# Splitting the causal attention's scores and exps anew between the expert units and the attention steps

### What does this kernel compute?

```python
xn = layernorm(x)
Q, K, V = heads(xn @ qw), heads(xn @ kw), heads(xn @ vw)     # 16 heads of 16
score = rope(Q) @ rope(K).T / 16 - 1e10 * (1 - tril)
attn = softmax(score) @ V
out_a = merge(attn) @ ow

combine = topk8_weights(sigmoid(l2norm(xn) @ l2norm(gate_w).T))
h = silu(xn @ w_gate[e]) * (xn @ w_up[e])                    # e of 16, and shared
out_f = sum_e combine[:, e] * (h @ w_down[e]) + shared
return x + out_a + out_f
```

### What does the change do?

- The first pass has two visits in each of units 3 to 8, the second of them after half of a down group (which is split in two), and ends at unit 10. Its order of tiles is new.
- The second pass takes four heads at a time in all of the banks 0 to 3; a step then waits for both exps of the step before. Steps of groups 0 and 1 (half of all) are in units 12 to 16 and between the last down groups; the other eight stand after the products with the values of a step of attention.
- The queries that carry their maximum are turned and copied in unit 11. Filling matmuls of the next sequence use bank 5 and turned outputs bank 4.
- From unit 10 on silu is a tanh on ScalarE, (tanh + 1) times gate on VectorE, and the factor one half in the product with up.

```diff
-AUX = ["xT", "qk0", "qk1", "qk2", "qk3", "cT", "v01", "v23", "kT01", "kT23", "qT01", "qT23", "m01", "m23"]
+AUX = ["xT", "qk0", "qk1", "qk2", "qk3", "v01", "cT", "v23", "kT01", "kT23", "qT01", "qT23", "m01", "m23"]
...
+VISITS = {(2, 0): (0, 0), (2, 1): (1, 0), (3, 1): (1, 1), (3, 2): (2, 0), (4, 1): (1, 2), (4, 2): (2, 1),
+          (5, 1): (1, 3), (5, 2): (2, 2), (6, 1): (0, 1), (6, 2): (3, 0), (7, 1): (0, 2), (7, 2): (3, 1),
+          (8, 1): (0, 3), (8, 2): (3, 2), (9, 1): (2, 3), (10, 1): (3, 3)}
+MAXES = list(VISITS.values())
 NMAX = len(MAXES)
 LN_STEPS, RT_STEPS = 11, 6
 EXPS = NG * NT * 2
-EARLY = NT * 2
+EARLY = NT * 4
+STEPS = NG * NT
+SILU_UNITS = 10
...
+    early = {0: ["xT"], 1: ["logits"], 2: ["qk0", "route"], 3: ["qk1", "rope0"], 4: ["qk2", "rope1"],
+             5: ["qk3", "rope2"], 6: ["v01", "rope3"], 8: ["cT"], 10: ["v23"]}
+    steps = [early.get(k, []) for k in range(STEPS)]
+    gaps = {(e, gap): [] for e in range(UNITS + LAG) for gap in range(4)}
     for where, name in (((0, 0), "kT01"), ((0, 0), "kT23"), ((1, 1), "qT01"), ((1, 1), "qT23"), ((10, 0), "vaug")):
         gaps[where].append(name)
-    slots = [(2, 0), (2, 1), (3, 0)] + [(e, 1) for e in range(3, UNITS - 1)]
-    assert len(slots) == NMAX
     for part in range(4):
-        gaps[4 + part, 2].append(f"ahead{part}")
-    for k, where in enumerate(slots):
+        gaps[11 + part, 2].append(f"ahead{part}")
+    for k, where in enumerate(VISITS):
         gaps[where].append(k)
-    gaps[UNITS - 1, 1] += ["m01", "m23"]
+    gaps[11, 1] += ["m01", "m23"]
+    for t in range(EARLY // 2):
+        gaps[12 + t, 1].append(f"quad{t}")
...
-        aux, ps, OUT = psum[:, 0:2, :], psum[:, 2:6, :], psum[:, 6:8, :]
+        aux, ps, OUT = psum[:, 0:2, :], psum[:, 0:4, :], psum[:, 6:8, :]
...
+        fill_ps = psum[:, 5, :]
...
+        def o_bank(g):
+
+            return psum[:, 0 if g == NG - 1 else 4, :]
...
-                    if ahead and e == 9:
+                    if ahead and e == 16:
                         root(b + 2)
                     if e < UNITS:
                         times_c(b, e)
                     if e >= 1:
                         low(b, e - 1)
-                if more:
-                    for q in range(2):
-                        causal(b + 1, q)
+                    if more and 13 <= e < UNITS:
+                        causal(b + 1, e - 13)
                 if ahead:
                     inverse_norm(b + 2)
                 if more:
-                    for q in range(2, EARLY):
+                    for q in range(UNITS - 13, EARLY):
...
-                if g >= 2 and q % 8 == 0:
-                    act.wait_ge(pv_done, NG * b + g - 1)
+                if g >= 2:
+                    act.wait_ge(pv_done, STEPS * b + NT * (g - 2) + j + 1)
...
+                if e < SILU_UNITS:
+                    act.activation(act4[:, e % 4, :], GATE, ACT.Silu, scale=1.0 / WS).then_inc(silu_done, 1)
+                else:
+                    act.activation(act4[:, e % 4, :], GATE, ACT.Tanh, scale=0.5 / WS).then_inc(tanh_done, 1)
...
-                for q in range(EARLY, EXPS):
-                    exp_step(b, q)
-                    if q >= 16 and q % 8 == 0:
-                        take_oT(b, q // 8 - 2)
+                for k in range(STEPS):
+                    if k in (4, 8):
+                        take_oT(b, k // 4 - 1)
                     if more:
-                        for name in STEP_FILLS[q]:
+                        for name in STEP_FILLS[k]:
                             task(b + 1, name)
+                    if k < 8:
+                        for pr in range(2):
+                            exp_step(b, EARLY + 2 * k + pr)
+                take_oT(b, NG - 2)
                 act.preload_act_table(ACT.Silu)
-                take_oT(b, NG - 2)
                 take_oT(b, NG - 1)
-                for e in range(UNITS + 1):
-                    for gap in range(3):
+                for e in range(UNITS + LAG):
+                    for gap in range(4):
+                        if gap == 0 and e == SILU_UNITS:
+                            act.preload_act_table(ACT.Exp)
                         if gap == 0 and e < UNITS:
                             silu(b, e, more)
-                            if e == UNITS - 1 and more:
-                                act.preload_act_table(ACT.Exp)
                         if e == 1 and gap == 0:
                             act.wait_ge(xres_in, 16 * (b + 1))
                             for k in range(KD):
                                 act.wait_ge(mT_full, KD * b + k + 1)
                                 act.activation(mhi[:, k, :], aux[:, k, :], ACT.Copy, scale=HS).then_inc(m_hi, 1)
-                        if gap == 1 and e == UNITS and more:
-                            for q in range(2):
-                                exp_step(b + 1, q)
-                        if gap == 1 and e >= 1:
+                        if gap == 1 and 1 <= e <= UNITS:
                             high(b, e - 1)
-                        if more and e < UNITS:
+                        if more:
                             for name in FILLS[e, gap]:
                                 task(b + 1, name)
-                if more:
-                    for q in range(2, EARLY):
-                        exp_step(b + 1, q)
...
+            def silu(b, e):
+                a = act4[:, e % 4, :]
+                dve.wait_ge(tanh_done, (UNITS - SILU_UNITS) * b + e - SILU_UNITS + 1)
+                dve.scalar_tensor_tensor(out=a, in0=a, scalar=1.0, in1=GATE, op0=ALU.add,
+                                         op1=ALU.mult).then_inc(silu_done, 1)
+
             def times_up(b, e):
                 a = act4[:, e % 4, :]
                 dve.wait_ge(u_full, UNITS * b + e + 1)
                 dve.wait_ge(silu_done, UNITS * b + e + 1)
-                dve.scalar_tensor_tensor(out=a, in0=UP, scalar=HS / WS, in1=a, op0=ALU.mult,
+                dve.scalar_tensor_tensor(out=a, in0=UP, scalar=HS / WS if e < SILU_UNITS else 0.5 * HS / (WS * WS), in1=a, op0=ALU.mult,
                                          op1=ALU.mult).then_inc(gu_done, 1)
...
+                            if e >= SILU_UNITS:
+                                silu(b, e)
...
-            def scores(b, q):
-
-                g, j, pr = q // 8, q // 2 % 4, q % 2
+                elif str(name)[:4] == "quad":
+                    scores(n, int(name[4:]))
+
+            def scores(b, t):
+
+                g, j = t // NT, t % NT
                 n = S - P * j
-                if q == 0:
-                    pe.wait_ge(aux_out, aux_no(b, "m01"))
-                if q == 2 * 8:
+                if t == 0:
                     pe.wait_ge(aux_out, aux_no(b, "m23"))
-                if q == 1:
-                    if not isinstance(b, int) or b > 0:
-                        pe.wait_ge(gu_done, UNITS * b)
-                if q >= 2:
-                    pe.wait_ge(exp_done, EXPS * b + q - 1)
-                for o in range(2):
-                    rows = slice(32 * (2 * pr + o), 32 * (2 * pr + o) + HD + 1)
-                    last = mm(ps[:, 2 * pr + o, 0:n], kT[rows, g, j * P:(j + 1) * P], qT[rows, g, j * P:S],
+                else:
+                    pe.wait_ge(exp_done, EXPS * b + 2 * t)
+                for r in range(4):
+                    rows = slice(32 * r, 32 * r + HD + 1)
+                    last = mm(ps[:, r, 0:n], kT[rows, g, j * P:(j + 1) * P], qT[rows, g, j * P:S],
                               start=True, stop=True)
-                last.then_inc(s2_full, 1)
+                    if r % 2 == 1:
+                        last.then_inc(s2_full, 1)
...
-            def down(b, e):
+            def down(b, e, half):
                 pe.wait_ge(lo_done, UNITS * b + e + 1)
-                for t in range(NT):
+                for t in range(2 * half, 2 * half + 2):
                     tok = slice(t * P, (t + 1) * P)
                     for h, part in ((hhi, 0), (hhi, 1), (hlo, 0)):
                         last = mm(out_t[t], h[:, e % 4, tok], wd[:, part, e, :], start=False, stop=(e == UNITS - 1 and h is hlo),
                                   skip_group_check=True)
-                last.then_inc(down_done, 1)
+                if half == 1:
+                    last.then_inc(down_done, 1)
...
             def body(b, more):
-                for q in range(EARLY, EXPS):
-                    scores(b, q)
-                    if q % 2 == 1:
-                        values(b, q // 8 - 1, q // 2 % 4)
-                    if q >= 16 and q % 8 == 3:
-                        outputs_by_token(b, q // 8 - 2)
+                for k in range(STEPS):
                     if more:
-                        for name in STEP_FILLS[q]:
+                        for name in STEP_FILLS[k]:
                             task(b + 1, name)
-                for j in range(NT):
-                    values(b, NG - 1, j)
-                    if j == 1:
```

(92 more changed lines are left out.)

24 lines of the change are left out of this document (10 added, 14 removed).

### What does the profiler show before the change?

One profiled execution on the slowest core, in us unless ns is written; L12 is line 12 of the kernel. 1 busy time (PEld: TensorE's weight loads), 2 busy tenths in 40 slices (PEclk: granted clock), 3 DMA queues, 4 the chain that ended last, 5 costly groups with the idle time before them and its releaser, 6 DMA issues.

```text
span 830.4 us, 17189 instructions
## 1 busy us (share of the span) xinstructions
PE 755.0 (91%) x6338; PEld 428.0 (52%) x6338; DVE 487.8 (59%) x886; ACT 474.2 (57%) x734; POOL 489.8 (59%) x562
## 2 busy tenths in 40 slices
PE   3655999999999999999999999999999899997997
PEld 1321366645665356644666356653666446662665
DVE  5691657754776647755578547656487554641321
ACT  2694843498236952398435972378533983358432
POOL 4177456654666547654675636665576546664675
PEclk9855999999999999999999999999999999999999
DMA  8603111210121102130112102120112101211000
GB/s 211 192 1 144 74 52 51 103 51 2 51 101 51 52 11 90 51 101 2 51 57 95 52 0 91 60 76 27 51 51 79 60 2 51 101 51 39 2 1 26
DMA packets 25482, 50.05 MB, mean 60 GB/s; under 512 B 2912, under 2 KB 19184, under 8 KB 21360
## 3 DMA queue, kind: packets, MB, share of 16 engines
q1 hardware_dynamic: 25456, 49.73, 17.5%
HBM read 45.27 MB, written 4.46 MB: 60 GB/s over the span
## 4 chain that ended last, share of the span: by engine, by line
PE 72%; ACT 14%; issue 6%; DVE 5%; POOL 2%; ACTq 1%; DMA 0%; DVEq 0%; POOLq 0%
PE psum L864 20%; PE psum L848 14%; PE psum L856 14%; ACT probs L423 7%; PE psum L815 4%; PE psum L801 4%; PE psum L776 3%; PE psum L773 3%; DVE qkpad L599 3%; PE psum L827 2%; PE psum L759 2%; ACT oT L430 2%; PE psum L874 2%; ACT qT L401 1%; ACT L454 1%
## 5 line engine op out<-in xcount | busy, mean ns | idle before, releaser
L333 POOL TENSOR_TENSOR act<-act,cbc 128x512 f32<-128x512 f32 x136 | 172.4, 1268 | 203.9 <-DVE act L628 203.9
L438 ACT ACTIVATE act<-psum 128x512 f32<-128x512 f32 x136 | 81.2, 597 | 280.6 <-PE psum L848 280.6
L599 DVE TENSOR_REDUCE qkpad<-psum 128x4 f16<-128x512 f32 (+3 forms) x128 | 189.6, 1489 | 29.8 <-PE psum L776 29.7
L864 PE MATMUL psum<-wd,hhi 128*128 128x256 f16 x1088 | 186.6, 274 | 0.7 <-POOL hlo L337 0.7
L423 ACT ACTIVATE probs<-psum 128x1024 f32<-128x1024 f32 (+3 forms) x256 | 169.6, 711 | 22.2 <-PE psum L801 18.7
L628 DVE SCALAR_TENSOR_TENSOR act<-psum,act 128x512 f32<-128x512 f32 x136 | 94.0, 691 | 130.6 <-PE psum L856 129.4
L337 POOL TENSOR_TENSOR hlo<-act,hhi 128x512 f16<-128x512 f32 x136 | 157.1, 1155 | 18.6 <-ACT hhi L444 18.6
L324 POOL TENSOR_SCALAR_AFFINE_SELECT probs<-probs 128x256 f32<-128x256 f32 x256 | 117.6, 477 | 74.4 <-ACT probs L423 72.5
L864 PE MATMUL psum<-wd,hlo 128*128 128x256 f16 x544 | 148.4, 273 | 0.0
L856 PE MATMUL psum<-xnT,wu 128*128 128x512 f16 x544 | 139.8, 380 | 0.0
L848 PE MATMUL psum<-xnT,wg 128*128 128x512 f16 x544 | 139.8, 380 | 0.0
(11 more groups left out here) (103 smaller groups left out, 718.7 us busy)
## 6 DMA issues: line engine op xcount, KB each, us to landing
cbc<-c_scratch SPq DMA_DIRECT2D x32, 1024.0 KB, 4.7
out_y<-mT SPq DMA_DIRECT2D x16, 256.0 KB, 2.3
xn<-in_L_attn_x SPq DMA_DIRECT2D x8, 256.0 KB, 3.2
cbc<-in_L_ffn_w_down SPq DMA_DIRECT2D x1, 2048.0 KB, 10.0
xres<-in_L_attn_x SPq DMA_DIRECT2D x8, 256.0 KB, 2.9
c_scratch<-cT SPq DMA_DIRECT2D x8, 32.0 KB, 1.6
qkvw<-in_L_attn_qw SPq DMA_DIRECT2D x1, 128.0 KB, 2.8
qkvw<-in_L_attn_kw SPq DMA_DIRECT2D x1, 128.0 KB, 2.7
```

The costliest lines, as they stand in the source:

```text
L333: pool.tensor_tensor(a, a, cbc[:, e, :], ALU.mult).then_inc(h_done, 1)
L599: dve.tensor_reduce(qkpad[:, i, 4 * g:4 * g + 4, HD], max_banks(n, k)[:, :, 0:P * (i + 1)], AX_X, ALU.max).then_inc(max_done, 1)
L864: last = mm(out_t[t], h[:, e % 4, tok], wd[:, part, e, :], start=False, stop=(e == UNITS - 1 and h is hlo), skip_group_check=True)
```

### What were the times without the change?

| what | value |
|---|---|
| median of 3 runs | 835.31 us |
| profiled execution | 832.22 us, span 830.4 us |
| TensorE matmuls busy | 755.0 us (91%) |
| TensorE weight loads busy | 428.0 us (52%) |
| VectorE busy | 487.8 us (59%) |
| ScalarE busy | 474.2 us (57%) |
| GpSimd busy | 489.8 us (59%) |
| exps on ScalarE (256, two heads each) | 169.6 us, 711 ns each |
| row maxima on VectorE (128) | 189.6 us, 1489 ns each |
| granted TensorE clock, mean | 0.971 |

### What was expected?

TensorE was taken to bound the kernel, its work and waits making the sum: -31 - 22 + 27 + 36 = +10 us. It predicted 844 us, range 822 to 856 us: faster 0.30, within 0.3% 0.12, slower 0.58.

### Faster or slower?

The edit cost 4.9% of the run time.

The changed kernel took 876.69 us (median of 4 runs, 875.47 to 877.53) against 836.0 us for the kernel before in the same comparison: a ratio of 1.0487, 95% interval 1.0466 to 1.0509. It is slower by some 41 us. The profiled execution took 876.30 us, with a span of 874.5 us.

What follows compares the result with a forecast made beforehand.

Steps and rivals of the forecast that it cites:

- the denser first pass: Units 3 to 8: second visit waits for the first one's maximum; TensorE idles 3.9 us a sequence, 27 us over 7.
- Half of the score steps fall away: Second pass: four heads run together, so half of 32 score steps go, about 3.9 us a sequence, 31 us over 8.
- the waits at the seam, between the last down groups and at the first product with the values: Attention's exps, output's banks and two short waits between the last down groups: 4.5 us a sequence, 36 us over 8.
- the wait for the output's banks: In attention: counted within the 4.5 us a sequence of new waits, with no size of its own.
- two short ones: Two waits between the last down groups, counted within the 4.5 us a sequence, with no size of their own.
- The old waits: At the seam and in attention: most of 3.2 us a sequence goes, 22 us over 7.
- The silu split ... should hide: The silu split, and the longer start, should hide; no time was put on them in the sum.
- A period misread: A whole sequence: taken as 93 us, with TensorE busy for 89.23 of them.
- attention and the units behind it, not the first pass: Rival: loss from work put into units 12 to 16 and attention's four-head exp waits; no chance given.

### Why was the prediction wrong?

The change was forecast to cost 8 or 9 us, at 844 us; it cost 41 us. The direction and the largest cost were right, the sum was not.

- **The main cause of the measured outcome is the denser first pass, 27 us of the 41.** Two visits a unit share one set of banks, and only 0.66 us of other matmuls lie between them, while VectorE needs 0.7 us for the product with up and then 0.7 to 1.2 us for the maximum. The kernel before with this part alone took 863.23 us against 836.21 us. The prediction put 0.9 us of idle time in each of units 3 to 5 and 0.4 us in each of units 6 to 8, or 27 us. With the maxima cut to 32 columns in the changed kernel, these units fell from 5.09 and 4.60 us to 4.20 us each. This step held, in its mechanism and in its size.
- **Half of the score steps fall away, 31 us: held for these matmuls.** Their busy time went from 73.6 us to 42.5 us. The Trainium skill, "TensorE: Matmul & The Clock Gate", in "Why this matters for your kernels", says that matmuls of few rows run at the same time when each is in a row group of its own. This trace agrees: four of 512 columns took 0.39 us (start 373.15, the next work at 373.48), two took 0.39 us before. All of TensorE's matmuls together were busy for only 8 us less, in part because others ran at a lower clock.
- **The step that failed: the waits at the seam, between the last down groups and at the first product with the values.** The forecast summed the new waits to 4.5 us a sequence: 4 us in attention (16 us of ScalarE against 12 us of TensorE), which leaves 0.5 us for the wait for the output's banks and "two short ones" between the last down groups. In attention it was about right: 3.8 us in the fourth sequence (3.3 us for exps, 0.5 us for copies). The three at the seam took 1.05, 1.72 and 1.01 us, or 3.8 us. The forecast gave the two short ones no length of their own, and didn't follow what stands ahead of these exps on ScalarE: a copy that waits for GpSimd's product. With the exps of one step put ahead of this copy the wait of 1.72 us fell to 0.19 us, and the kernel took 868.65 us. The third was for GpSimd's first masked probabilities. From gate of unit 16 to gate of unit 0 the new waits are 7.2 to 7.6 us in six sequences and 7.0 us in the seventh, some 20 us more than 4.5 us each.
- **The old waits went as forecast, but there were more of them:** 3.7 us in six sequences and 5.1 us in the seventh, where the forecast had 3.2 us. That is 5 us the other way.
- **In attention the exps' length is what TensorE waits for.** A step's two exps (1.94 us at 512 columns) and the copies between them form one chain through one set of banks. With the exps there cut to 128 columns the kernel took 852.12 us, 24.6 us less, of which by the estimate below some 8 us came with the clock, which fell nowhere in attention there. Over 5 us a sequence of matmul work was removed from the stretch from unit 16 to unit 0 or moved ahead (the scores alone were 73.6 / 8 = 9.2 us a sequence, and three quarters of 42.5 / 8, or 4.0 us, remain there), and 0.6 to 1.5 us came back in six sequences; the seventh stretch grew by 2.8 us.
- **"The silu split ... should hide": it did not.** From unit 10 on gate waits for VectorE, which does a part of silu and is also given the centring of a later sequence. Its 2.99 us in unit 14 held up the gate of unit 16: unit 15 took 4.15 us in the six sequences that centre, and 3.31 us in the one that does not, 5 us in all. The prediction didn't look at where the centring and its root had moved. With both some units earlier the kernel took 863.46 us, 13 us less.
- **A period misread.** The forecast called a sequence 93 us; from gate of unit 0 to gate of unit 0 it was 95.90 us. The window that was read held less than a sequence. No term of the sum was worked out from it.
- **TensorE's clock had no place in the sum.** It fell to half in attention, which the kernel before ran at full clock. An estimate: three stretches took 0.9 us more than the three in which it didn't fall (36.35 against 35.42 us), and in the last attention the products with the values were busy for 15.68 us against 11.24 us before and the turning of the outputs for 2.89 us against 1.97 us. Together that is some 8 us of the 41.

The forecast missed by 33 us. The new waits beyond 4.5 us a sequence (20 us), the held gate (5 us) and the clock (8 us, an estimate), less the 5 us of old waits, make some 28 us of it; what the rest is stays open. The rival "attention and the units behind it, not the first pass" falls for the larger part: the first pass alone gives 27 us, and all the other parts together some 14 us net, as their waits ate more than the saved matmuls gave. The experiments' gains aren't to be summed to 41 us: they overlap with what the change saves, and with both maxima and attention's exps cut short the kernel took 820.28 us, below the kernel before. No run changed the clock alone, so what its fall costs stays an estimate.

### What carries over to other kernels?

Before work is packed denser on the bounding engine, write down the chain through each buffer that is single: who fills it, what the reader's engine does first, how long it reads, and how much other work stands between two fillings. Work that leaves one stretch is a gain only if that stretch isn't then held by another engine's order: here over 5 us a sequence of matmuls left the stretch from the last unit through attention, and at most 1.5 us came back. And when one engine takes over a part on the bounding engine's path (silu on VectorE), each long background job in its queue becomes a wait.

### What did the runs show of the hardware?

TensorE's granted clock fell to half, from 2.4 to 1.2 GHz, inside the changed kernel's attention, which the kernel before ran at 1.00 throughout. Windows of the changed kernel's last attention (window, us, busy us and instructions of each engine, granted clock, DMA share, GB/s):

```profile
788.00:790.00 2.00, 1.53 (x16) 0.45 (x20) 0.37 (x1) 0.10 (x1) 0.43 (x2) 1.00 0.34 111
790.00:792.00 2.00, 0.75 (x12) 0.10 (x4) 0.00 (x0) 1.84 (x2) 0.50 (x2) 1.00 0.48 156
792.00:794.00 2.00, 0.97 (x16) 0.27 (x12) 0.00 (x0) 1.51 (x2) 0.87 (x3) 0.84 0.06 17
794.00:796.00 2.00, 1.41 (x20) 0.51 (x20) 0.00 (x0) 1.35 (x3) 1.07 (x3) 0.50 0.41 117
...
798.00:802.00 4.00, 3.41 (x24) 1.23 (x24) 0.26 (x1) 3.26 (x4) 1.22 (x3) 0.50 0.00 0
...
806.00:810.00 4.00, 4.00 (x36) 1.79 (x32) 0.68 (x2) 0.00 (x0) 0.00 (x0) 0.50 0.00 0
810.00:812.00 2.00, 2.00 (x22) 0.58 (x15) 0.00 (x0) 1.77 (x2) 0.00 (x0) 0.90 0.03 8
```

TensorE was busy for 0.75 and 0.97 of 2 us, while it waited for exps, and then the clock was 0.50 for some 17 us. The eight products of 512 columns took 1.07 us at the full clock (start 788.47) and 1.94 us at half (795.63). The fall came behind waits, so a wait may cost twice: with the exps cut short the clock stayed at 1.00 here, and this stretch fell by 9.6 us, where the others fell by 1.8 to 2.7. The products with the values in this stretch, in the kernel before and in the changed kernel (window, us, busy us and instructions of TensorE's matmuls and weight loads, ScalarE and GpSimd, granted clock, DMA share, GB/s):

```profile
736.21:769.76 33.55, 11.24 (x128) 2.82 (x128) 0.00 (x0) 0.00 (x0) 1.00 0.16 56
...
776.88:813.24 36.36, 15.68 (x128) 3.75 (x128) 0.00 (x0) 0.00 (x0) 0.77 0.16 52
```

The Trainium skill, "TensorE: Matmul & The Clock Gate", in "Part 1: The HAM clock gate", names the same two levels and says that the lower one is the default, from which activity releases the clock. The trace agrees in that the low stretch of the last attention begins behind its least busy windows.

The same code, in the same place of the loop, met it in some sequences only: from gate of unit 16 to gate of unit 0 it took 36.33 to 36.36 us in the first three and 35.42 to 35.43 us in the next three. In the third the windows show 0.64 and 0.50:

```profile
390.00:392.00 2.00, 1.80 (x19) 0.49 (x16) 1.51 (x14) 1.89 (x5) 1.08 (x3) 0.64 0.37 110
392.00:394.00 2.00, 2.00 (x10) 0.27 (x10) 1.83 (x8) 1.64 (x4) 0.77 (x2) 0.50 0.00 0
```

In the next one, 102.3 us later, both windows show 1.00. With the centring placed earlier the fall met three of six again, and these stretches took 35.0 to 35.2 us against 34.1 us: so 0.9 to 1.1 us for one such fall. A lower clock need not cost time, though: runs of the kernel before took 834.40 us at a mean clock of 1.000 and 834.46 us at 0.966. In its profiled execution the clock is low from 40 to 80 us, in the start, where TensorE had work for 21 of 40 us and waited for the others anyway.
